# A graph-attention and expert kernel: the output projection folded into v, transposed logits, other waits for GpSimd

## The chip, the cores and the metric

One core of a Trainium2 chip. The time is the device time in microseconds of one execution, the median of several runs.

## What is computed

32 graphs of 512 nodes with 256 features; adjacency 0 or 1. Per graph a LayerNorm, masked attention with ReLU projections, an output projection, a residual; then over all 16384 rows a LayerNorm and eight experts, two of them chosen per row.

```python
v = relu(xn @ Wv + bv); q = relu(xn @ Wq + bq); k = relu(xn @ Wk + bk)
scores = q @ k.T                       # 512 x 512
att = softmax(scores * mask - NEG * (1 - mask))
x = x + relu((att @ v) @ Wo + bo)
t = layernorm(x)
logits = t @ router_w.T                # top 2 of 8, weights rw
x = x + t + sum over chosen e of rw[e] * (gelu(t @ w1[e] + b1[e]) @ w2[e] + b2[e])
```

## The kernel before, in words

It is written engine by engine: each engine has its own function (`sync_attention`, `gpsimd_attention`, `scalar_attention`, `vector_attention`, `tensor_attention`), a list of instructions in a fixed order, with semaphores between them. No scheduler moves anything; an engine that waits holds up all that stands behind in its own list. After attention come `sync_experts` to `tensor_experts`, which the change leaves alone.

**Products in three parts.** A 32-bit operand is split in `hi` (a rounded copy that ScalarE writes) and `lo` (the rest, a subtraction on VectorE, `lo_of`, L628), and `split3` (L1000 to L1002) adds three products: hi by hi, hi by lo, lo by hi. So each product on TensorE is followed by a copy on ScalarE out of the PSUM bank and a split on VectorE before the next product can read it.

**One graph on TensorE** (`graph` in `tensor_attention`): scores of four tiles of 128 nodes (each 6 products of 512 columns into banks 4 to 7), with the ranks of the routing of graph g - 2 in their midst (`route_ranks`, L1050 and L1052); v (28 products of 256 columns, four of them the bias, L1089); transposes of the probabilities P (L1098) and of the next graph's normalised x (`xnT`, L1008); the attention product, o transposed = v.T times P.T (24 products of 512 columns into banks 0 and 1); q and k of the next graph (`qk`); the transposes of the LayerNormed rows of graph g - 1 for the router (`route_in`, L1024), their logits (`route_logitsT`, then `route_logits`, L1041, which multiplies by the 16x8 matrix `fold` to add the hi and lo halves and turns the logits); the output projection in two halves (`project`, Wo by oT).

**VectorE** in a graph: times_mask (L789) and add_mask (L794, which also takes the row minimum) of each score tile, with small steps of the routing of g - 2 between them; rows of gates (L719), residual of g - 1 (L877), splits of v (L627) and P, `slots_out` (L739, the destinations for the scatters), statistics of the second LayerNorm (`stats2`: bn_stats L632, bn_aggr L636, `neg_mean` L641, `var_eps` L642) and of the first for g + 2 (`stats1`), splits of oT, q, k and xn2T, `projected` (L868), `route_choose` (L678 to L692).

**GpSimd** in a graph: half of the scatters of g - 2 (eight indirect DMAs of 128 rows per graph, L432), the root 1/sqrt(var) of the second LayerNorm (L400, L402), `apply2` (L409, the normalised rows that `route_in` reads), the other half of the scatters, ids (L416, L418), `base` (L424, x1 + rows, 1024 numbers a partition), the root of the first LayerNorm of g + 2, and `neg_of_mask` of g + 1 (L393, 2048 numbers a partition), which add_mask reads. **ScalarE** applies the first LayerNorm (`apply1`, L495, waits for that root), then the exponent of the routing (`route_exp`, L577), the exponentials of the four tiles (L542), the copies of v, P, x, oT, q and k. The SP queue loads x_norm, adj and x_res and stores x1.

In eight of the graphs' pairs one expert matrix is split as well (ScalarE L581, VectorE L884), after the even graph.

What a scatter waits for, and the loop over the graphs on GpSimd:

```python
def scatter(g, q, some=range(T)):
    wait_apart(pool, id_ready, g + 1)
    wait_apart(pool, gates_ready, g + 1)
    wait_apart(pool, slots_ready, g + 1)
```

`wait_apart` is a wait followed by an instruction that holds the place; `early(g, n)` is true for the first n graphs only.

## Time and profile before

| | us |
|---|---|
| median of 3 runs | 1530.03 (1529.74 to 1531.70) |
| the profiled execution | 1531.08 |
| its span, first to last instruction | 1529.4 |
| TensorE busy | 1433.9 (94%) |
| VectorE busy | 1224.5 (80%) |
| GpSimd busy | 991.8 (65%) |
| ScalarE busy | 929.6 (61%) |

The profile is of one execution. PE is TensorE, DVE VectorE, ACT ScalarE, POOL GpSimd, SP the queue that issues most DMAs. Busy shares are averages over the span, in which the attention graphs take the first two thirds and the experts the rest. A timeline has one row for an instruction or a run of like ones: start, duration, engine, line of the kernel, operation, destination and sources. What stands in brackets is the engine's idle time before it and what ended that. TensorE's products overlap, so the distance from start to start, not the duration, is what one costs.

### The profile page before, as it was taken

What the parts mean: (1) busy time and instruction counts of PE and PEld (TensorE: products, weight loads), DVE (VectorE), ACT (ScalarE), POOL (GpSimd) and SP (SyncE); (2) the same over time, 40 slices, a digit from 0 to 9 for tenths busy, and PEclk for the clock granted to TensorE, in tenths of its full rate; (3) what the DMA queues carried; (4) which work ended last, traced back from release to release, by engine and by line L of the source; (5) the groups of instructions that cost most, each with busy time, mean ns of one, the idle gap of its engine ahead of it and who ended that gap; (6) DMA issues with size and microseconds to landing.
All of it is one profiled execution on the core that took longest, in us unless ns stands there. A gap on an engine that the chain in (4) does not pass through costs nothing. (4 is left out here: it accounts for less than half of the span.)

```text
span 1529.4 us, 38265 instructions
## 1 busy us (share of the span) xinstructions
PE 1433.9 (94%) x9886; PEld 1283.1 (84%) x9887; DVE 1224.5 (80%) x3738; ACT 929.6 (61%) x1939; POOL 991.8 (65%) x951
## 2 busy tenths in 40 slices
PE   5999999999999999999999999589999999999992
PEld 4888888888888888888888888379999999999992
DVE  5789988988998898888889888767777767776661
ACT  4555565655556555555656555357777777777771
POOL 4254565466556646655664664768888888888886
PEclk9999999999999999999999999779999999999996
DMA  8433333433343333334334332278999888998875
GB/s 267 162 113 134 132 112 124 140 112 113 125 146 109 122 126 139 113 125 150 112 122 149 109 118 93 90 178 149 147 149 151 147 136 147 144 147 146 141 109 63
DMA packets 146291, 203.09 MB, mean 133 GB/s; under 512 B 14326, under 2 KB 103306, under 8 KB 146250
## 3 DMA queue, kind: packets, MB, share of 16 engines
q0 software_dynamic: 52560, 75.73, 28.1%
q1 hardware_dynamic: 93508, 126.77, 26.1%
q8 instruction: 15, 0.25, 0.1%
q14 instruction: 24, 0.20, 0.0%
q10 hardware_dynamic: 184, 0.15, 0.0%
HBM read 110.12 MB, written 92.48 MB: 132 GB/s over the span
## 5 line engine op out<-in xcount | busy, mean ns | idle before, releaser
L432 POOL DMA_INDIRECT rows_dram<-rows,slot x256 | 255.2, 997 | 354.8 <-DVE slot L739 275.9
L1275 POOL DMA_INDIRECT out_rows<-y,token x270 | 424.4, 1572 | 92.1 <-issue 45.7
L1410 PE MATMUL bank<-xT_hi,now 128*128 128x256 f32 x540 | 164.6, 305 | 0.0
L542 ACT ACTIVATE prob<-prob,neg_max 128x512 f32<-128x512 f32 x128 | 92.1, 720 | 102.2 <-DVE neg_max L794 102.2
L1412 PE MATMUL bank<-xT_hi,now 128*128 128x256 f32 x540 | 152.9, 283 | 0.0
L1410 PE MATMUL bank<-w_hi,h_hi 128*128 x540 | 152.5, 282 | 0.0
L1411 PE MATMUL bank<-xT_lo,now 128*128 128x256 f32 x540 | 152.5, 282 | 0.0
L1411 PE MATMUL bank<-w_lo,h_hi 128*128 x540 | 152.3, 282 | 0.0
L1412 PE MATMUL bank<-w_hi,h_lo 128*128 x540 | 151.9, 281 | 0.0
L495 ACT ACTIVATE xn<-x_norm,norm_bias,rstd 128x256 f32<-128x256 f32 x128 | 66.6, 591 | 117.3 <-POOL norm_bias L402 117.3
L628 DVE TENSOR_TENSOR qk_lo<-bank,qk_hi 128x512 fp32r<-128x512 f32 x128 | 88.1, 689 | 54.2 <-ACT bank L513 54.0
L1314 ACT ACTIVATE h_hi<-bank,b_all 128x256 fp32r<-128x256 f32 x270 | 113.3, 471 | 29.8 <-PE bank L1412 23.2
L1298 ACT CAST xT_hi<-bank 128x512 fp32r<-128x512 f32 x135 | 79.2, 586 | 75.1 <-PE bank L1426 74.5
L1378 DVE TENSOR_TENSOR h_lo<-bank,h_hi 128x512 fp32r<-128x512 f32 x135 | 92.9, 688 | 33.6 <-ACT bank L1314 31.5
L1359 DVE TENSOR_SCALAR y<-bank,gate 128x256 f32<-128x256 f32 x270 | 117.0, 475 | 1.9 <-PE bank L1412 1.9
L512 ACT ACTIVATE qk_hi<-bank,bias_qk 128x512 fp32r<-128x512 f32 x128 | 89.3, 698 | 35.8 <-PE bank L1002 31.4
L1314 ACT ACTIVATE bank<-bank,b_all 128x256 f32<-128x256 f32 x270 | 109.6, 452 | 0.0
L553 ACT CAST oT_hi<-bank 128x512 fp32r<-128x512 f32 x64 | 37.6, 587 | 116.8 <-PE bank L1002 113.2
L1368 DVE COPY token<-xrow 128x2 uint32<-128x2 uint32 x135 | 31.1, 230 | 95.4 <-DMA out_rows<-y,token 82.7
L1000 PE MATMUL bank<-qk_hi 128*128 128x512 f32 x256 | 103.6, 405 | 2.1 <-DVE qk_lo L628 2.1
L1000 PE MATMUL bank<-w_hi,v_hi 128*128 128x512 f32 x256 | 103.5, 404 | 0.9 <-DVE w_hi L628 0.9
L1304 ACT CAST now<-w_hi 128x512 fp32r x135 | 83.8, 621 | 33.1 <-issue 14.9
(217 smaller groups left out, 4953.2 us busy)
## 6 DMA issues: line engine op xcount, KB each, us to landing
xrow<-rows_dram SPq DMA_DIRECT2D x135, 272.0 KB, 3.7
adj_t<-in_adj SPq DMA_DIRECT2D x32, 1024.0 KB, 5.4
x_norm<-in_x SPq DMA_DIRECT2D x32, 512.0 KB, 3.5
x_res<-in_x SPq DMA_DIRECT2D x32, 512.0 KB, 4.1
out_rows<-x SPq DMA_DIRECT2D x32, 512.0 KB, 2.9
out_rows<-y,token POOLq DMA_INDIRECT x270
w_lo<-in_L_ffn_w SPq DMA_DIRECT2D x16, 256.0 KB, 5.9
rows_dram<-rows,slot POOLq DMA_INDIRECT x256, 2.5
```

Of the source, the lines that this page charges most:

```text
L432: pool.indirect_dma_start(rows_dram, bass.IndirectOffsetOnAxis(ap=slot[:, q, k, t:t + 1], axis=0), rows[:, q, t, :], None).then_inc(scatte ...
L512: act.activation(qk_hi[:, u, :], bank[4 + u][:], ACT.Relu, bias=bias).then_inc(qk_hi_ready, 1)
L542: act.activation(prob[:, t, :], prob[:, t, :], ACT.Exp, bias=neg_max[:, t:t + 1], scale=-1.0, accum_out=row_sum[:, t:t + 1]).then_inc(prob ...
L628: return dve.tensor_tensor(dst, src, hi.bitcast(F32), ALU.subtract)
L1000: pe.matmul(dst, a_hi, b_hi, start=start, stop=False)
L1275: pool.indirect_dma_start(out, bass.IndirectOffsetOnAxis(ap=token[:, s, t:t + 1], axis=0), y[:, s, t, :], None, compute_op=ALU.add).then_i ...
L1314: i = act.activation(h_hi[:, s % HSLOTS, c, :] if half else full, full, ACT.Gelu, bias=b1_all[:, bass.ds(e, 1), c:c + 1].rearrange("p o c ...
L1359: i = dve.tensor_scalar(y[:, s, t, :], bank[4 + s % YBANKS][:, t * D:(t + 1) * D], gate[:, s, t:t + 1], None, ALU.mult)
L1378: dve.tensor_tensor(both(h_lo[:, s % HSLOTS]), bank[2 + s % 2][:], both(h_hi[:, s % HSLOTS]).bitcast(F32), ALU.subtract).then_inc(h_lo_don ...
L1410: pe.matmul(dst, a_hi, b_hi, start=start, stop=False)
L1411: pe.matmul(dst, a_hi, b_lo, start=False, stop=False)
L1412: return pe.matmul(dst, a_lo, b_hi, start=False, stop=stop)
```

## The change

**The projection goes ahead of attention.** (P v) Wo = P (v Wo). TensorE makes v transposed for the next graph at the end of a graph (`vT`, 12 products of 512 columns, bias on ScalarE together with the ReLU, like q and k), and then, in place of v, v Wo (24 products of 256 columns, no bias). The attention product gives y at once, tile by tile: 48 products of 256 columns, P on the stationary side. `project`, oT, `bias_v` and the products with `ones` go. P is transposed tile by tile, each as soon as its exponential is done, with xnT between the third and the fourth.

**Routing on TensorE.** The logits are turned by four transposes into a bank and VectorE adds the halves as it reads them (tensor_reduce for copy, `fold` goes). The ranks take 5 instructions for 14, over a tile of zeros behind `chosen_bf`. `route_in` comes after the second attention tile, `route_logitsT` after q's first half, the logits after its second.

**VectorE.** The residual of a graph comes in the graph itself, right after `projected`, and its statistics (`stats2`) right after the residual; `route_choose` between the splits of q and those of k.

**GpSimd.** All eight scatters of a graph are issued one graph later, at the start of the graph's list. Root, apply2, ids and base wait for `shift_ready` (all four add_masks of the graph), the next root of the first LayerNorm and neg_mask for `x1_ready` (the residual of the graph). **ScalarE** does route_exp ahead of apply1, and v's and P's copies between the exponentials. **SP** loads x_res first.

```diff
@@ sync_attention: graph
+                    if not first:
+                        wait_apart(sp, x1_ready, 2 * g)
+                        sp.dma_start(x_res[:], tiles(x_rows, g)).then_inc(xres_loaded, 16)
                     if load_after:
...
-                        wait_apart(sp, x1_ready, 2 * g)
-                        sp.dma_start(x_res[:], tiles(x_rows, g)).then_inc(xres_loaded, 16)
@@ gpsimd_attention: graph
-                    if not early(g):
-                        scatter(g - 2, 1 - q, range(EARLY_TILES))
+                    if not early(g, 3):
+                        scatter(g - 3, q)
+                    wait_apart(pool, shift_ready, 4 * g + 4)
                     if not first:
                         root("2", g - 1, xn2_ready)
                         apply2(g - 1, q, pair)
-                    if not early(g):
-                        scatter(g - 2, 1 - q, range(EARLY_TILES, T))
-                    if not first:
                         write_ids(g - 1, q, pair)
+                    if last:
+                        scatter(g - 2, 1 - q)
+                    elif not first:
                         base(g - 1, q)
+                    if not last:
+                        wait_apart(pool, x1_ready, 2 * g + 2)
                     if load_after:
                         root("1", g + 2, xn_ready)
                     if not last:
-                        wait_apart(pool, shift_ready, 4 * g + 4)
                         neg_of_mask(g + 1)
@@ scalar_attention
+                def vT(g, c):
+                    act.wait_ge(vT_psum, 2 * g + c + 1)
+                    bias = bias_qkv[:, 2, c:c + 1]
+                    act.activation(vT_hi[:, c, :], bank[c][:], ACT.Relu, bias=bias).then_inc(vT_hi_ready, 1)
+                    act.activation(bank[c][:], bank[c][:], ACT.Relu, bias=bias).then_inc(vT_relu, 1)
...
+                    exp_of(0)
+                    exp_of(1)
+                    v_of(0)
+                    exp_of(2)
+                    v_of(1)
+                    probT(0)
+                    exp_of(3)
+                    probT(1)
+                    probT(2)
@@ vector_attention: graph, the second half
+                    probT(3)
                     dve.reciprocal(row_inv[:], row_sum[:]).then_inc(inv_ready, 1)
-                    if not first:
-                        stats2(g - 1, q)
                     if load_after:
                         stats1(g + 2)
...
                     projected(g, 0)
-                    if not first and not last:
-                        route_choose(g - 1)
-                    projected(g, 1)
-                    if last:
+                    residual(g, 1 - q, 0)
+                    if not first:
                         for c in range(C):
                             route_in(g - 1, c)
+                    projected(g, 1)
+                    residual(g, 1 - q, 1)
+                    stats2(g, 1 - q)
...
+                    qk(g + 1, 0)
+                    qk(g + 1, 1)
+                    if not first:
+                        route_choose(g - 1)
+                    qk(g + 1, 2)
+                    qk(g + 1, 3)
+                    for c in range(C):
+                        vT(g + 1, c)
@@ tensor_attention
-                        i = pe.matmul(bank[3][:, t * E:(t + 1) * E], logitsT[:, t * P:(t + 1) * P], fold[:], start=True, stop=True)
+                        i = pe.transpose(bank[3][:, t * 2 * E:(t + 1) * 2 * E], logitsT[:, t * P:(t + 1) * P],
+                                         ident[0:2 * E, 0:2 * E])
...
+                    pe.matmul(bank[2][:, 0:(T + 1) * E], before[:], chosen, start=True, stop=False)
+                    for s in range(1, T + 1):
+                        i = pe.matmul(bank[2][:, s * E:(T + 1) * E], ones_bf[:], chosen[:, 0:(T + 1 - s) * E], start=False, stop=(s == T))
...
+                    def attend(t):
+                        pe.wait_ge(probT_hi_ready, 4 * g + t + 1)
+                        pe.wait_ge(probT_lo_ready, 4 * g + t + 1)
+                        dst = bank[t // 2][:, (t % 2) * D:(t % 2 + 1) * D]
+                        for m in range(T):
+                            i = split3(dst, probT_hi[:, t, m * P:(m + 1) * P], probT_lo[:, t, m * P:(m + 1) * P],
+                                       v_hi[:, m, :], v_lo[:, m, :], m == 0, m == T - 1)
+                        if t % 2 == 1:
+                            i.then_inc(y_psum, 1)
...
+                    xnT(g + 1)
+                    probT(T - 1)
                     pe.wait_ge(v_lo_ready, 2 * g + 2)
...
+                    attend(0)
+                    attend(1)
                     pe.wait_ge(xnT_hi_ready, 2 * g + 4)
                     pe.wait_ge(xnT_lo_ready, 2 * g + 4)
-                    for u in range(3):
-                        qk(g + 1, u)
                     if not first:
                         route_in(g - 1, q)
-                    qk(g + 1, 3)
+                    attend(2)
+                    attend(3)
+                    qk(g + 1, 0)
                     if not first:
                         route_logitsT(g - 1)
-                    project(g, 0)
+                    qk(g + 1, 1)
                     if not first:
                         route_logits(g - 1)
-                    project(g, 1)
...
+                    qk(g + 1, 2)
+                    qk(g + 1, 3)
+                    for i in range(2):
+                        pe.wait_ge(y_ready, 4 * g + 2 * i + 2)
+                        vT(g + 1, i)
```

GpSimd's list for one graph of the loop, before (the root with `neg_mean,rstd` behind it stands twice: first for the second LayerNorm, then for the first):

```order
L432 DMA rows_dram<-rows,slot 134144x272 x4
L400 TENSOR_TENSOR rstd<-var_eps,minus_half 128x4
L402 TENSOR_TENSOR norm_bias<-neg_mean,rstd 128x4
L409 TENSOR_SCALAR rows<-x,rstd,norm_bias 128x256 x4
L432 DMA rows_dram<-rows,slot 134144x272 x4
L416 CAST rows<-id_f 128x4
L418 TENSOR_SCALAR id_f<-id_f 128x4
L424 TENSOR_TENSOR x<-x,rows 128x1024
L400 TENSOR_TENSOR rstd<-var_eps,minus_half 128x4
L402 TENSOR_TENSOR norm_bias<-neg_mean,rstd 128x4
L393 TENSOR_SCALAR neg_mask<-adj_t 128x2048
```

The same in the changed kernel, from the scatters to neg_mask:

```order
L430 DMA rows_dram<-rows,slot 134144x272 x8
L398 TENSOR_TENSOR rstd<-var_eps,minus_half 128x4
L400 TENSOR_TENSOR norm_bias<-neg_mean,rstd 128x4
L407 TENSOR_SCALAR rows<-x,rstd,norm_bias 128x256 x4
L414 CAST rows<-id_f 128x4
L416 TENSOR_SCALAR id_f<-id_f 128x4
L422 TENSOR_TENSOR x<-x,rows 128x1024
L398 TENSOR_TENSOR rstd<-var_eps,minus_half 128x4
L400 TENSOR_TENSOR norm_bias<-neg_mean,rstd 128x4
L391 TENSOR_SCALAR neg_mask<-adj_t 128x2048
```

All eight scatters now stand ahead of the roots, and none stands between apply2 and base; before the first root there is a wait for the masks, and before the second a wait for the residual.

VectorE's list from the last statistics of a graph to the routing choice, before (`oT_lo` to the logits):

```order
L628 TENSOR_TENSOR oT_lo<-bank,oT_hi 128x512 x2
L628 TENSOR_TENSOR qk_lo<-bank,qk_hi 128x512
L628 TENSOR_TENSOR qk_lo<-bank,qk_hi 128x512
L628 TENSOR_TENSOR xn2T_lo<-bank,xn2T_hi 128x512 x2
L628 TENSOR_TENSOR qk_lo<-bank,qk_hi 128x512
L628 TENSOR_TENSOR qk_lo<-bank,qk_hi 128x512
L868 SCALAR_TENSOR_TENSOR y_sb<-bank,row_inv,bo_rows 128x256 x2
L678 COPY logits<-bank 128x32
```

And in the changed kernel, from the projected tiles on (`x` is the residual's x1, `st` and `mv` the statistics of the second LayerNorm):

```order
L886 SCALAR_TENSOR_TENSOR y_sb<-bank,row_inv,bo_rows 128x256 x2
L895 SCALAR_TENSOR_TENSOR x<-y_sb,x_res 128x512
L638 TENSOR_TENSOR xn2T_lo<-bank,xn2T_hi 128x512 x2
L886 SCALAR_TENSOR_TENSOR y_sb<-bank,row_inv,bo_rows 128x256 x2
L895 SCALAR_TENSOR_TENSOR x<-y_sb,x_res 128x512
L642 BN_STATS st<-x 128x6 x4
L646 BN_AGGR mv<-st 128x2 x4
L651 TENSOR_SCALAR neg_mean<-mv 128x4
L652 TENSOR_SCALAR var_eps<-mv 128x4
L638 TENSOR_TENSOR qk_lo<-bank,qk_hi 128x512
L638 TENSOR_TENSOR qk_lo<-bank,qk_hi 128x512
L692 TENSOR_REDUCE logits<-bank 128x32
```

Residual and second statistics now stand between `y_sb` and the splits of q and k, and the splits of oT are gone; those of vT come after k's.

## Rows read from the trace of the kernel before

**Rows 1.** Timeline, TensorE, 53 and 945 us: start, us, what, [idle <-releaser].
```profile
53.29 0.40 PE L1000 MATMUL bank<-qk_hi 128*128 128x512 f32 x1
...
945.06 0.40 PE L1000 MATMUL bank<-qk_hi 128*128 128x512 f32 x1
```

**Rows 2.** Timeline of TensorE through one graph, 502.30 to 531.54 us.
```profile
502.30 0.40 PE L1000 MATMUL bank<-qk_hi 128*128 128x512 f32 x1
...
508.23 0.28 PE L1089 MATMUL bank<-bias_v,ones 128*128 128x256 f32 x1
...
511.44 0.28 PE L1002 MATMUL bank<-wv_hi,xnT_lo 128*128 128x256 f32 x1
...
514.55 0.47 PE L1000 MATMUL bank<-w_hi,v_hi 128*128 128x512 f32 x1
...
520.22 0.39 PE L1000 MATMUL bank<-xnT_hi,wq_hi 128*128 128x512 f32 x1
...
524.33 1.03 PE L1024 MATMUL bank<-ident,rows 128*128 128x128 f32 x8
...
529.03 1.05 PE L1041 MATMUL bank<-fold,logitsT 16*128 16x8 f32 x8
530.01 0.38 PE L1000 MATMUL bank<-wo_hi,oT_hi 128*128 128x256 f32 x1
...
531.54 0.40 PE L1000 MATMUL bank<-qk_hi 128*128 128x512 f32 x1
```

**Rows 3.** Windows, the same graph: busy us of PE, PEld, DVE, ACT, POOL; then clock, DMA.
```profile
502.30:531.54 29.24, 29.23 (x185) 24.85 (x184) 25.61 (x86) 18.13 (x37) 17.12 (x21) 1.00 0.38 128
```

**Rows 4.** Timeline of GpSimd, 514 to 534 us: scatters, root, neg_mask.
```profile
514.64 1.06 POOL L432 DMA_INDIRECT rows_dram<-rows,slot  x1 [8.92 <-DVE slot L739]
...
519.84 1.04 POOL L400 TENSOR_TENSOR rstd<-var_eps,minus_half 128x4 f32<-128x4 f32 x1 [0.32 <-DVE var_eps L642]
...
523.84 1.05 POOL L432 DMA_INDIRECT rows_dram<-rows,slot  x1 [0.18 <-issue]
...
531.62 1.04 POOL L400 TENSOR_TENSOR rstd<-var_eps,minus_half 128x4 f32<-128x4 f32 x1
...
533.14 1.93 POOL L393 TENSOR_SCALAR neg_mask<-adj_t 128x2048 f32<-128x2048 f32 x1 [0.20 <-issue]
```

**Rows 5.** Timeline of VectorE, 80 to 83 and 505 to 523 us.
```profile
80.22 0.19 DVE L678 COPY logits<-bank 128x32 f32<-128x32 f32 x1
...
82.39 0.87 DVE L868 SCALAR_TENSOR_TENSOR y_sb<-bank,row_inv,bo_rows 128x256 f32<-128x256 f32 x2
...
505.97 0.18 DVE L700 TENSOR_REDUCE gate_sum<-expo 128x4 f32<-128x32 f32 x1 [0.86 <-ACT expo L577]
...
510.64 0.19 DVE L719 TENSOR_TENSOR rows<-gates,gate_sum 128x32 f32<-128x32 f32 x1
...
519.49 0.17 DVE L642 TENSOR_SCALAR var_eps<-mv 128x4 f32<-128x4 f32 x1
...
521.97 1.28 DVE L628 TENSOR_TENSOR oT_lo<-bank,oT_hi 128x512 fp32r<-128x512 f32 x2
```

**Rows 6.** Timeline of GpSimd, end of the attention graphs, 945 to 975 us.
```profile
945.15 1.92 POOL L393 TENSOR_SCALAR neg_mask<-adj_t 128x2048 f32<-128x2048 f32 x1
...
970.63 1.14 POOL L432 DMA_INDIRECT rows_dram<-rows,slot  x1 [0.30 <-issue]
...
972.34 2.34 POOL L424 TENSOR_TENSOR x<-x,rows 128x1024 f32<-128x1024 f32 x1
```

**Rows 7.** Timeline of VectorE, the same stretch.
```profile
945.70 1.39 DVE L687 CAST top_at<-top_at 128x8 f32<-128x8 uint32 x1
...
971.57 1.41 DVE L632 BATCH_NORM_STATS2 st<-x 128x6 f32<-128x256 f32 x4
...
973.62 1.08 DVE L641 TENSOR_SCALAR neg_mean<-mv 128x4 f32<-128x4 f32 x1
```

**Rows 8.** DMA issues by line, the page's part 6: KB each, us to landing.
```profile
rows_dram<-rows,slot POOLq DMA_INDIRECT x256, 2.5
```

More of the change, by code:

```diff
@@ L463, in gpsimd_attention @@
                 graph(1, 0, 0)
-                with pool.Fori(1, G // 2 - 1) as i:
+                graph(2, 1, 0)
+                graph(3, 0, 1)
+                with pool.Fori(2, G // 2 - 1) as i:
                     graph(2 * i, 1, i - 1)
@@ L828, in graph @@
+                    probT(0)
                     if late:
                         slots_out(g - 2, 1 - q)
-                    for m in range(T):
-                        dve.wait_ge(probT_hi_ready, 4 * g + m + 1)
-                        lo_of(probT_lo[:, m, :], bank[4 + m][:], probT_hi[:, m, :], False).then_inc(probT_lo_ready, 1)
-                        if 1 <= m <= C and not last:
-                            xnT(g + 1, m - 1)
+                    probT(1)
+                    probT(2)
+                    if not last:
+                        for c in range(C):
+                            xnT(g + 1, c)
@@ L835, in graph @@
+                    probT(3)
                     dve.reciprocal(row_inv[:], row_sum[:]).then_inc(inv_ready, 1)
-                    if not first:
-                        stats2(g - 1, q)
                     if load_after:
                         stats1(g + 2)
-                    for c in range(C):
-                        dve.wait_ge(o_hi_ready, 2 * g + c + 1)
-                        lo_of(oT_lo[:, c, :], bank[c][:], oT_hi[:, c, :], False).then_inc(o_lo_ready, 1)
-                    if not last:
-                        for u in range(2 * C):
-                            if u == C and not first:
-                                for c in range(C):
-                                    route_in(g - 1, c)
-                            qk(g + 1, u)
@@ L903, in vector_attention @@
                 graph(G - 1, 0, last=True, load_after=False)
-                for i in range(2):
-                    residual(G - 1, 1, i)
-                stats2(G - 1, 1)
-                route_choose(G - 2)
                 def experts(some):
@@ L1068, in tensor_attention @@
                     qk(0, u)
+                for c in range(C):
+                    vT(0, c)
                 def graph(g, q, first=False, last=False):
@@ L1081, in graph @@
                         i.then_inc(score_psum, 1)
+                    if early(g, 1):
+                        pe.wait_ge(lo_made, 4)
+                    pe.wait_ge(vT_hi_ready, 2 * g + 2)
+                    pe.wait_ge(vT_lo_ready, 2 * g + 2)
                     for i2 in range(2):
-                        if not first:
-                            pe.wait_ge(y_ready, 4 * g - 2 + 2 * i2)
                         for j in range(2):
@@ new lines, in graph @@
+                    for t in range(T - 1):
+                        probT(t)
+                    if not early(g):
+                        pe.wait_ge(ranks_read, g - 1)
+                    if last:
+                        probT(T - 1)
+                        pe.wait_ge(v_lo_ready, 2 * g + 2)
+                        attend(0)
+                        route_in(g - 1, q)
+                        attend(1)
+                        route_logitsT(g - 1)
+                        attend(2)
+                        route_logits(g - 1)
+                        attend(3)
+                        return
```

199 lines of the change are left out of this document (83 added, 116 removed).

## The prediction, made before the changed kernel was run

> **What bounds the kernel now.** The page's shares of the span average over two halves, so I went on by stage. The change touches the 32 attention graphs and their two ends alone. TensorE's timeline dates the graphs by their first score product: the second starts at 53.29, the last at 945.06, so 30 graphs take 891.8 us, 29.73 each [rows 1]. One without other work, from 502.30 to 531.54, takes 29.24 [rows 2]; the mean is above that mostly because eight graphs have expert matrices to split as well. The windows view of those 29.24 us has TensorE busy for 29.23, VectorE for 25.61, ScalarE for 18.13, GpSimd for 17.12 [rows 3].
>
> TensorE never rests by that, but its fullness hides a loop that is just as long. GpSimd's first scatter waits 8.92 us for VectorE's slots; four scatters, root, apply2, four more scatters and base bring it to 531.62, where the next root starts [rows 4]. Behind that root's norm_bias stand ScalarE's LayerNorm and then its exponent, and VectorE waits 0.86 for the exponent at 505.97 [rows 5], ahead of the masks; from there it works without rest past the slots to the statistics on which the root at 519.84 waits [rows 4, 5]. By rows: 505.97 to 519.84 is 13.9, on to 531.62 it is 11.8, root to exponent are the remaining 3.5; together the 29.24. TensorE and this loop bind together.
>
> **The change, part by part.** Scattering a graph later cuts that loop: no root waits for slots of its own graph, and ScalarE finds norm_bias a graph early. What is late next is TensorE or VectorE.
>
> *TensorE's sum* per graph, in pitches (start to start) of rows 2. A 512-column product takes 0.228 (18 from 520.22 to 524.33), one of 256 takes 0.119 (27 from 508.23 to 511.44). Scores and ranks take 5.93, the ranks what is above 24 x 0.228: 0.45 for 14 small instructions. Now there are 5: I take 0.3 (bounds 0.15 and 0.45), so 5.8. v loses its four bias products: 24 x 0.119 = 2.86, was 28 x 0.119 = 3.33. The transposes, 511.56 to 514.55, take 2.99: 3.0. The attention product becomes 48 products of 256 columns, 5.8 with a switch of 0.1, where 24 of 512 took 5.67. From 520.22 to 531.54 it is 11.32, and there the projection (24 x 0.119 = 2.86) becomes vT (12 x 0.23 = 2.76); the logits, 0.98 from 529.03 to 530.01 in 8 instructions, become 4 transposes: 0.5 by the count (bounds 0.25 and 0.98); one more switch, 0.1: 10.8. Sum **28.2**, 1.0 below 29.24; 27.8 with the cheap ends.
>
> *VectorE's chain* from the scores of a graph to those of the next. Operations over 128x512 follow each other by 0.6 (two in 1.28 with the second's tail [rows 5]). The last score tile is seen at 5.95 (5.8, and 0.17 by which a product's row of 0.40 outlasts its pitch); one multiply and two mask-adds end at 7.8. The stretch from 510.64 to 521.97, 11.33 without rest, holds what still lies between in the new order: weights, places, slots, two residuals, the splits of v, P and x, both statistics [rows 5]; it has 0.2 in which GpSimd held a statistics operation: 11.1. In the chain now besides: four projected tiles (0.87 for two, 0.9 with the residual's wait for them: 1.8), xn2T's splits 1.2, the first three of q and k 1.8, the routing choice 2.17 (80.22 to 82.39) [rows 5]: 7.0. Waits for ScalarE's copies: 1.0 (v's second half is out at 8.8 and copied by 9.4, VectorE is there at 8.9; the second P copy stands behind the fourth exponential; bounds 0.5 and 1.5). The last k split and its way to TensorE 0.85, residual to statistics on its own semaphore 0.15. Sum 7.8 + 11.1 + 7.0 + 1.0 + 0.85 + 0.15 = **27.9**. vT's splits fall into the wait for the first scores. So does the expert work: 7.8, less 0.95 until vT's splits are done, less 5.3 of masks and gate steps, leaves 1.5 of rest for 1.0 of it, and the long graphs lose their surplus.
>
> *GpSimd's new waits.* Behind shift_ready stand root2, apply2, ids and base. TensorE needs apply2's rows after the second attention tile, 14.4 into the graph; they are there at 8.0 + 4.0 = 12 (root at 519.84, apply2 done by 523.84 [rows 4]). Behind x1_ready stand the next root, neg_mask and then the scatters, and here I see the cost. VectorE's last residual ends about 20.8 into the graph; call that R. The root starts 0.2 later (as 519.84 after var_eps' end at 519.66) and neg_mask 1.5 after the root (531.62, 533.14) [rows 4, 5], for 1.92 [rows 6]: from R + 1.7 to R + 3.6. VectorE goes from the residual straight into the statistics of the same tile, and neg_mean comes 2.05 after their first operation, at R + 2.06. It is of the kind that GpSimd holds up: it took 1.08 and ended with GpSimd's base (973.62 + 1.08 = 974.70; 972.34 + 2.34 = 974.68), and a cast begun 0.55 into a neg_mask took 1.39, to 947.09, neg_mask to 947.07 [rows 6, 7]. So VectorE stands until R + 3.6, **1.4 us in every graph** beyond the operation's own 0.17 (var_eps, its like, at 519.49 [rows 5]; bounds: nothing, if neg_mean gets in first; 1.9, a whole neg_mask). Nothing hides that: the splits on which the next scores wait stand behind it. 27.9 + 1.4 = **29.3**.
>
> The Trainium skill, page "SBUF — State Buffer", section "SBUF: two separate sides", has a port pair of VectorE and GpSimd locked for a whole instruction, the loser fully blocked, which speaks against neg_mask at this place; the two pairs of rows above agree to 0.02 us.
>
> *Off the path.* The x_res load goes ahead of x_norm and adj on SP's queue, behind a residual long done, and is wanted 17 us later. bias_v, fold and the ReLU in v's split go at no price on the path; ScalarE's vT passes, 1.4 more than oT's copies, fit 18.13 of 29 us [rows 3].
>
> *The ends.* vT of graph 0 comes ahead of the first scores, 2.8, mostly beside the splits for which these wait: +1 (0 to 3). In the last graph oT and the projection no longer stand between product and residual: statistics close at 974.7 now, 29.6 after the start [rows 1, 7]; I get the last tile at 22, then 0.9, 0.7 and 2.2, so 25.8, and base no longer delays the root behind them by 0.7: -4.5 (-2 to -7).
>
> **Sum.** 30 x 29.3 = 879.0: -12.8; +1 and -4.5: -16.3. The profiled execution took 1531.08: 1514.8. The median of the runs is 1.05 lower, so **1514**. With the chain at 28.8 to 29.9 its own range is 1499 to 1532.
>
> **Rivals.**
> 1. *Not held.* If neg_mask comes 0.4 later than reckoned, neg_mean goes first and TensorE's 28.2 binds, VectorE's 27.9 beside it: 846, so -45.8 - 3.5, 1481 by the median; 1472 where the cheap ends leave 27.9. For it: the margin is a third of a microsecond. Against: GpSimd is idle at that moment and both start from the same residual, so it goes alike in all graphs. Chance 0.17.
> 2. *The surplus stays.* If the expert splits don't fit the rest before the masks, the 0.49 by which the 30 graphs exceed 29.24 in the mean stays: +14.6, 1529. Against: 1.5 of rest for 1.0 of work. 0.08.
> 3. *Scatters held, slower.* All eight now run in one piece, 1.3 each (four from 514.64 to 519.84 [rows 4]), from 24.5 to 34.9, into the next graph's mask-adds; they land 2.5 later [rows 8], 8.1 into that graph. apply2 wants them at 9.6, and base, ending at 14.8, must be over before the first statistics close at 16.4. Held by more than 1.5 + 1.6 = 3.1 us a graph, base runs into these, and VectorE is held twice. With a mask-add of 0.6 in front of each, 4.8, that is 1.7 a graph: 1514 + 51 = 1565; at most base's 2.34: 1584. Against: a scatter beside two residuals took 1.14 and 0.30 of gap [rows 6], 0.14 more than 1.3, and 8 x 0.14 = 1.1 stays below. 0.12.
> 4. The change may do less than it says: four transposes as dear as eight small products (0.98) leave TensorE 28.7, still below 29.3, and the forecast stands.
>
> The Trainium skill, same page, box on the "DVE blocks DMA" trap, has GpSimd unable to write descriptors while VectorE holds the pair in a two-port mode; that would feed rival 3, and the row of 1.14 shows little of it.
>
> **The numbers.** Forecast 0.63, rivals 1 to 3 0.17, 0.08 and 0.12. A measurement of this kernel tells 0.2%, 3 us, from no change: 1527 to 1533. Below lie rival 1 and most of the forecast (0.57): 0.74; within, the rest of the forecast's upper part (0.05) and rival 2: 0.13; above, rival 3 and the forecast's edge (0.01): 0.13. The range 1472 to 1533 leaves out rival 3 and the low edge of rival 1. The likeliest is 1514.
>
> **What would show it.** Score starts 29.3 apart in all graphs; neg_mean of the second statistics at some 1.5 us, ending with neg_mask; TensorE waiting about 1.1 for the last k split; no wait of GpSimd at slots, none of ScalarE at norm_bias. Wrong if the starts are 28 apart and neg_mean keeps 0.17 (rival 1), if scatters follow each other by over 1.7 (rival 3), or if ScalarE's copies and not the hold make the chain long.

## The result, and the profile after

The changed kernel takes 1514.1 us (1513.0 to 1515.0, 4 runs), the kernel before in the same comparison 1529.9: a ratio of 0.9895, with a 95% interval from 0.9878 to 0.9912. The profiled execution took 1515.0, its span is 1513.3. On the page VectorE's share has risen, TensorE's has fallen:

```profile
span 1513.3 us, 37872 instructions
PE 1382.6 (91%) x9726; PEld 1244.0 (82%) x9727; DVE 1236.5 (82%) x3736; ACT 974.3 (64%) x2002; POOL 987.7 (65%) x951
```

The first score products of the second graph, of one in the middle and of the last, from TensorE's timeline (they answer to [rows 1, 2]):

```profile
54.93 0.47 PE L1014 MATMUL bank<-qk_hi 128*128 128x512 f32 x1 [0.66 <-DVE qk_lo L638]
...
728.31 0.47 PE L1014 MATMUL bank<-qk_hi 128*128 128x512 f32 x1 [1.66 <-DVE qk_lo L638]
...
931.55 0.39 PE L1014 MATMUL bank<-qk_hi 128*128 128x512 f32 x1
```

30 graphs now take 876.6 us, 29.22 each, where they took 891.8. From the fifth graph on they lie 29.26 to 29.38 apart, those with expert matrices too, so rival 2 did not come; only the last of the 30, which has no root ahead of neg_mask and whose neg_mean takes 0.17, takes 27.47. The bracket says what ends the wait of TensorE ahead of a graph: VectorE's last k split. The windows view of the graph that ends at 728.31 answers to [rows 3]: TensorE has 1.65 us of rest in it, VectorE 0.79 more work than before.

```profile
699.04:728.31 29.27, 27.62 (x177) 23.64 (x178) 26.40 (x86) 18.20 (x37) 17.05 (x21) 1.00 0.39 128
```

Where VectorE's time goes shows in the timelines of VectorE and GpSimd around the second statistics of that graph:

```profile
719.12 0.69 DVE L895 SCALAR_TENSOR_TENSOR x<-y_sb,x_res 128x512 f32<-128x512 f32 x1
719.85 1.41 DVE L642 BATCH_NORM_STATS2 st<-x 128x6 f32<-128x256 f32 x4
721.41 0.38 DVE L646 BATCH_NORM_AGGREGATE mv<-st 128x2 f32<-128x6 f32 x4 [0.15 <-DVE st L642]
721.89 1.61 DVE L651 TENSOR_SCALAR neg_mean<-mv 128x4 f32<-128x4 f32 x1
723.40 0.16 DVE L652 TENSOR_SCALAR var_eps<-mv 128x4 f32<-128x4 f32 x1
723.47 1.28 DVE L638 TENSOR_TENSOR qk_lo<-bank,qk_hi 128x512 fp32r<-128x512 f32 x2
...
720.16 1.03 POOL L398 TENSOR_TENSOR rstd<-var_eps,minus_half 128x4 f32<-128x4 f32 x1 [6.26 <-DVE x L895]
...
721.55 1.92 POOL L391 TENSOR_SCALAR neg_mask<-adj_t 128x2048 f32<-128x2048 f32 x1
```

The end of the residual (719.12 and 0.69) lets GpSimd go; root and neg_mask follow, neg_mask from 721.55 to 723.47. neg_mean, four numbers in each partition, begins 0.34 after neg_mask and ends with it: 1.61 where its like, var_eps, takes 0.16. I call that the hold. In 28 of the 56 statistics between 100 and 900 us (all the second ones) neg_mean is stretched so, by 40.5 us together; no other operation of VectorE is stretched there but the cast of the slots in every other graph, by 0.1. Scatters follow each other by 1.27 and GpSimd waits at no slots; ScalarE does not wait for norm_bias.

At the end, base of the last graph but one, which the change puts behind the last second application, meets the cast of the slots (VectorE turns the destinations of the scatters into integers; answers to [rows 6, 7]):

```profile
963.50 2.35 POOL L422 TENSOR_TENSOR x<-x,rows 128x1024 f32<-128x1024 f32 x1
...
963.86 2.02 DVE L754 CAST slot<-slot_f 128x8 uint32<-128x8 f32 x1
```

From the last graph's start to the end it takes 581.8 us, before 584.3.

### The profile page after: what moved, and what is told of

It reads as the page before. It is cut to its first block and busy times, and to the rows that moved or that the text cites. A ratio compares the mean times of both kernels' runs of the same rounds, so it can differ in the third digit from the quotient of the medians.

```text
span 1513.3 us, 37872 instructions
## 1 busy us (share of the span) xinstructions
PE 1382.6 (91%) x9726; PEld 1244.0 (82%) x9727; DVE 1236.5 (82%) x3736; ACT 974.3 (64%) x2002; POOL 987.7 (65%) x951
## 3 DMA queue, kind: packets, MB, share of 16 engines
q0 software_dynamic: 52560, 75.73, 27.9%
## 5 line engine op out<-in xcount | busy, mean ns | idle before, releaser
L398 POOL TENSOR_TENSOR rstd<-var_eps,minus_half 128x4 f32<-128x4 f32 x64 | 66.1, 1034 | 313.7 <-DVE x L895 187.8
L510 ACT ACTIVATE qk_hi<-bank,bias_qkv 128x512 fp32r<-128x512 f32 x128 | 88.1, 688 | 162.5 <-PE bank L1016 162.5
L1014 PE MATMUL bank<-v_hi,w_hi 128*128 128x256 f32 x512 | 148.0, 289 | 0.0
L1016 PE MATMUL bank<-v_hi,w_hi 128*128 128x256 f32 x512 | 142.4, 278 | 0.0
L1015 PE MATMUL bank<-v_lo,w_hi 128*128 128x256 f32 x512 | 142.3, 278 | 0.0
L803 DVE SCALAR_TENSOR_TENSOR prob<-bank,adj_t 128x512 f32<-128x512 f32 x128 | 88.5, 692 | 28.9 <-PE bank L1016 24.6
L1014 PEld LDWEIGHTS bank<-qk_hi 128*128 128x128 f32 x256 | 48.0, 188 | 69.5 <-issue 61.1
```

Source lines behind the costliest of these rows:

```text
L1014: pe.matmul(dst, a_hi, b_hi, start=start, stop=False)
L1015: pe.matmul(dst, a_hi, b_lo, start=False, stop=False)
L1016: return pe.matmul(dst, a_lo, b_hi, start=False, stop=stop)
```

## The experiments

All are compared with the kernel before (1529.4 to 1530.2 us in these comparisons). "A graph" is the mean of the 30 graphs from the second start to the last.

| kernel | time, us | ratio, 95% interval | a graph, us |
|---|---|---|---|
| before | 1529.9 | 1 | 29.73 |
| changed | 1514.1 | 0.9878 to 0.9912 | 29.22 |
| e1, mask after statistics | 1515.5 | 0.9886 to 0.9926 | 29.36 |
| e2, mask before root | 1499.2 | 0.9783 to 0.9816 | 28.81 |
| e3, before + scatters later | 1506.7 | 0.9835 to 0.9868 | 28.87 |
| e4, changed, scatters back | 1889.6 | 1.2337 to 1.2378 | 41.23 |
| e5, e2 + split scatters | 1475.9 | 0.9636 to 0.9668 | 27.97 |
| e6, changed + split scatters | 1515.7 | 0.9896 to 0.9929 | 29.23 |
| e7, changed, no wait for residual | 1468.7 | 0.9591 to 0.9623 | 27.82 |
| e8, e3 + routing edits | 1485.2 | 0.9695 to 0.9728 | 28.20 |
| e9, e7, no wait for masks | 1486.2 | 0.9693 to 0.9726 | 28.36 |
| e10, e7, base last in tail | 1480.2 | 0.9661 to 0.9694 | 27.83 |
| e11, changed, products for logits | 1518.6 | 0.9910 to 0.9943 | 29.32 |
| e12, e7, products for logits | 1479.0 | 0.9655 to 0.9687 | 28.08 |

**e1: neg_mask behind neg_mean.**

```diff
@@ gpsimd_attention: graph (the changed kernel)
                     if not last:
+                        wait_apart(pool, var_ready["2"], g + 1)
                         neg_of_mask(g + 1)
```

> The changed kernel, in which GpSimd also waits for var_eps of the second statistics before neg_mask, so that neg_mask starts after neg_mean instead of beside it. Theory (neg_mean is held by neg_mask and nothing else bounds the graph at 29.3): neg_mean falls from 1.61 to about 0.17 us, TensorE's wait for the last k split from 1.67 to under 0.4, the distance of two graphs from 29.3 to 27.8 to 28.1, the time to 1472 to 1482 us. Rival (the graph is bound elsewhere, by ScalarE's copies or by the two-operand splits that neg_mask then meets): the distance stays above 29.0, the time 1505 or more.

The hold on the second statistics is gone, and the time is not: 1515.5. The timelines of GpSimd and VectorE in one of its long graphs (it starts at 696.80, the next 31.61 later):

```profile
711.13 2.17 POOL L407 TENSOR_SCALAR rows<-x,rstd,norm_bias 128x256 f32<-128x256 f32 x4 [4.83 <-DMA rows_dram<-rows,slot]
...
714.30 2.40 DVE L896 SCALAR_TENSOR_TENSOR x<-y_sb,x_res 128x512 f32<-128x512 f32 x1
...
722.58 0.17 DVE L652 TENSOR_SCALAR neg_mean<-mv 128x4 f32<-128x4 f32 x1
```

neg_mean at 722.58 is free. But neg_mask now waits 1.0 us behind the root for var_eps, and with it the scatters come late: those of the graph before begin 2.6 us ahead of this graph's start (694.22), in the changed kernel 4.6 (723.76, 728.31). apply2 waits 4.83 us for them to land, base comes late and holds a residual for 2.40 (own time 0.69). Between 100 and 900 us, such holds of 1.2 to 1.7 stand on 15 residuals, and holds of 2.1 to 2.2 on neg_mean or var_eps of the first statistics in 6 other graphs. Three graphs in the middle in which none of these is held take 28.0 to 28.1, the distance that the theory gave to all. My theory missed by this: the place of neg_mask also sets the place of the scatters, and theirs that of base.

**e2: neg_mask earlier.**

```diff
@@ gpsimd_attention: graph (the changed kernel)
+                    if not last:
+                        neg_of_mask(g + 1)
                     if load_after:
                         root("1", g + 2, xn_ready)
-                    if not last:
-                        neg_of_mask(g + 1)
```

> The changed kernel with neg_mask ahead of the root of the first statistics instead of behind it, so that it starts 1.4 us earlier against the same work of VectorE. Theory (a hold lasts to the end of neg_mask): neg_mask ends at about the time at which neg_mean is due, neg_mean takes 0.2 to 0.6 us, the distance of graphs is 27.9 to 28.4, the time 1474 to 1490 us. Rival (any neg_mask beside the second statistics costs the same, their first operations included): distance 29.0 or more, time over 1505.

1499.2: between the two. Graphs alternate, 27.8 to 27.9 and, mostly, 29.4 to 30.4. neg_mean of the second statistics takes 0.21 to 0.25 in both kinds. Here is a long one (597.02 to 626.44) in the timelines of GpSimd, VectorE and SP; the last row is GpSimd's second application in the short one behind it:

```profile
604.15 0.99 POOL L430 DMA_INDIRECT rows_dram<-rows,slot  x1 [0.30 <-issue]
...
610.59 2.17 POOL L407 TENSOR_SCALAR rows<-x,rstd,norm_bias 128x256 f32<-128x256 f32 x4 [3.98 <-DMA rows_dram<-rows,slot]
...
613.26 2.40 POOL L422 TENSOR_TENSOR x<-x,rows 128x1024 f32<-128x1024 f32 x1
...
614.29 1.92 DVE L895 SCALAR_TENSOR_TENSOR x<-y_sb,x_res 128x512 f32<-128x512 f32 x1
...
604.08 0.37 SPq L330 DMA_DIRECT2D adj_t<-in_adj  x1
...
636.74 2.17 POOL L407 TENSOR_SCALAR rows<-x,rstd,norm_bias 128x256 f32<-128x256 f32 x4 [0.84 <-DMA rows_dram<-rows,slot]
```

The last scatter is issued in the same moment as the 1 MB load of the adjacency (604.08 by SP's queue), and its rows move only when most of that is through: from 605.0 to 608.4 us the load's queue moves 0.74 MB and the scatter's nothing. The DMA view of 608 to 609 us (queue, packets, MB, share of 16 engines):

```profile
q1 hardware_dynamic: 195, 0.39, 100.5%
q0 software_dynamic: 6, 0.02, 5.3%
```

From the end of its issue to apply2 it is 5.4 us (605.14 to 610.59); in the short graph the last scatter is issued 1.0 us ahead of the adjacency load (632.43, 633.40), and it is 3.3. Behind a short graph the next scatters begin later: 2.2 us ahead of the next start (594.79, 597.02), behind a long one 3.0 (623.46, 626.44). So long and short alternate.

**e3: the scatters alone, in the kernel before.**

```diff
@@ gpsimd_attention: graph (the kernel before)
-                    if not early(g):
-                        scatter(g - 2, 1 - q, range(EARLY_TILES))
+                    if not early(g, 3):
+                        scatter(g - 3, q)
                     if not first:
                         root("2", g - 1, xn2_ready)
                         apply2(g - 1, q, pair)
-                    if not early(g):
-                        scatter(g - 2, 1 - q, range(EARLY_TILES, T))
...
+                    if last:
+                        scatter(g - 2, 1 - q)
```

> The kernel before with one part of the change: the eight scatters issued one graph later, in one piece at the head of GpSimd's list, which waits for no slots of the graph before. Theory (the surplus over TensorE's own work comes from GpSimd's wait for the slots, which puts off neg_mask and the masks): 30 graphs fall from 891.8 to 876 to 883 us, the time to 1514 to 1522. Rival (the surplus has another cause): the time stays within 2 us of 1530.

1506.7: one part of the change gains 22.9 us, more than the whole. Graphs lie 28.85 to 29.01 apart from the third on, those with expert work too, 866.0 for the 30, below the 876 to 883 of the theory, and TensorE has no rest (windows view of 291 us):

```profile
600.00:891.00 291.00, 291.00 (x1837) 250.75 (x1836) 254.47 (x868) 169.85 (x342) 182.41 (x202) 1.00 0.38 129
```

**e4: the scatters back to where they were in time, in the changed kernel.**

```diff
@@ gpsimd_attention: graph (the changed kernel)
-                    if not early(g, 3):
-                        scatter(g - 3, q)
+                    if not early(g):
+                        scatter(g - 2, 1 - q)
...
-                    if last:
-                        scatter(g - 2, 1 - q)
-                    elif not first:
+                    if not first and not last:
                         base(g - 1, q)
```

> The changed kernel with the scatters where they were in time: of the graph two before, at the head of GpSimd's list, so that it waits for the slots again before it takes the root of the second statistics. Theory (the loop slots, scatters, root, second application, base, root, neg_mask, add_mask, slots): eight scatters of 1.27 us, 11 us of GpSimd's other work and 7.2 us from the first add_mask to the slots make 28.6 us or more; with holds of VectorE by GpSimd at other places than now the distance is 28.6 to 30.0, the time 1495 to 1535. Rival (the lag of the scatters does not matter, the hold of neg_mean by neg_mask alone sets the graph): 29.3 and 1514, with neg_mean still at 1.6 us.

1889.6, 41.2 a graph: a loop it is, but a longer one than mine. GpSimd's timeline, and the waits view of 623 to 665 us (waiter, releaser: total, times, longest):

```profile
634.99 1.07 POOL L430 DMA_INDIRECT rows_dram<-rows,slot  x1 [16.58 <-DVE slot L752]
```

```profile
PE bank L1044 <- POOL rows L407: 11.4, 1, 11.4
```

In the new order route_in stands among the attention products. With the scatters ahead of apply2, TensorE waits 11.4 us for its rows, and with it wait the residual, the next neg_mask and the next slots. I had left TensorE out of the loop. A smaller part is TensorE's clock: it falls in that rest, and when the rows are there it is granted 0.52 of full speed, so for most of the time the lower of its two levels (windows view of 648 to 652 us); route_in takes 1.59 from start to start there, in the changed kernel 0.79.

```profile
648.00:652.00 4.00, 3.11 (x15) 3.14 (x16) 1.20 (x2) 1.18 (x2) 3.40 (x5) 0.52 0.00 0
```

With the scatters at this place, the new order costs far more than it gives.

**e5 and e6: four of the eight scatters into GpSimd's rest behind base.** e6 has this edit alone, e5 also the exchange of e2.

```diff
@@ gpsimd_attention: graph (the changed kernel)
                     if not early(g, 3):
-                        scatter(g - 3, q)
+                        scatter(g - 3, q, range(T // 2, T))
...
                     elif not first:
                         base(g - 1, q)
+                        if not early(g):
+                            scatter(g - 2, 1 - q, range(T // 2))
```

> The changed kernel with neg_mask ahead of the root (as in the run with the mask before the root) and with the first four of the eight scatters issued a graph earlier, right behind base, where GpSimd idles 3.8 to 5.8 us for the residual. Theory (what kept the run with the mask before the root at 28.8 a graph is the last scatter landing behind the adjacency load, so that apply2 and base came 3 us late and base held the residual for 1.2 us in every other graph): apply2 starts less than 1 us after norm_bias in all graphs, no residual is held, the distance is 27.7 to 28.0 in all graphs, the time 1468 to 1477 us. Rival (the alternation of 27.8 and 29.4 has another cause, such as the two row buffers): the alternation stays, 1495 or more.

> The changed kernel with the first four of the eight scatters issued a graph earlier behind base, and neg_mask left behind the root of the first statistics. Theory (in the changed kernel neg_mask's hold of neg_mean sets the graph, and the scatters' place is free): neg_mean stays at 1.6 us, the distance at 29.3, the time within 3 us of 1514. Rival (the scatters' place alone is what costs): 1500 or less.

Both nearly as expected. e5 takes 1475.9; the alternation shrinks to 27.86 and 28.14, and no residual is stretched (a cast of the routing choice is, in 14 graphs, by 0.25, and the cast of the slots by 0.1). e6 takes 1515.7, with neg_mean at 1.54 to 1.68 in the graphs that have a root and a neg_mask. The two kernels differ only in the order of root and neg_mask, so this pair shows best what the hold costs: 1.26 us a graph, 40 us in all. In e5 (GpSimd's and VectorE's timelines) neg_mask starts right behind the residual and ends 0.20 after neg_mean begins:

```profile
688.74 1.92 POOL L391 TENSOR_SCALAR neg_mask<-adj_t 128x2048 f32<-128x2048 f32 x1 [1.08 <-DVE x L897]
...
690.46 0.23 DVE L653 TENSOR_SCALAR neg_mean<-mv 128x4 f32<-128x4 f32 x1
```

In the changed kernel, then, the place of the scatters does not count; it counts once neg_mask has moved.

**e7: without the wait for the residual.**

```diff
@@ gpsimd_attention: graph (the changed kernel)
-                    if not last:
-                        wait_apart(pool, x1_ready, 2 * g + 2)
                     if load_after:
                         root("1", g + 2, xn_ready)
```

> The changed kernel without GpSimd's new wait for the residual: root and neg_mask follow as soon as the first statistics are there, some 3.3 us earlier, and so do the scatters. Theory (the hold is a matter of where neg_mask falls): neg_mask then runs from 17.9 to 19.8 us into the graph, ends before neg_mean (22.8) is due, and neg_mean takes 0.2 us; what is left is whether it holds the first residual at 17.3. If not, the distance is 27.7 to 28.0 and the time 1468 to 1478; if the residual is held to neg_mask's end (1.5 to 1.9 us more), 29.0 to 29.4 and 1508 to 1517. Rival (the wait for the residual is what makes the change faster): over 1520.

1468.7, the fastest of all and 45 us below the changed kernel; graphs 27.8 to 27.95 apart, but for the first and the last of the 30 (27.5). GpSimd's and VectorE's timelines (the graph starts at 719.75):

```profile
736.28 1.03 POOL L398 TENSOR_TENSOR rstd<-var_eps,minus_half 128x4 f32<-128x4 f32 x1 [1.55 <-DVE var_eps L650]
...
737.86 1.92 POOL L391 TENSOR_SCALAR neg_mask<-adj_t 128x2048 f32<-128x2048 f32 x1
740.05 1.41 POOL L430 DMA_INDIRECT rows_dram<-rows,slot  x1 [0.28 <-issue]
...
737.01 0.69 DVE L893 SCALAR_TENSOR_TENSOR x<-y_sb,x_res 128x512 f32<-128x512 f32 x1
737.62 1.28 DVE L636 TENSOR_TENSOR xn2T_lo<-bank,xn2T_hi 128x512 fp32r<-128x512 f32 x2
738.82 0.86 DVE L884 SCALAR_TENSOR_TENSOR y_sb<-bank,row_inv,bo_rows 128x256 f32<-128x256 f32 x2
739.83 0.69 DVE L893 SCALAR_TENSOR_TENSOR x<-y_sb,x_res 128x512 f32<-128x512 f32 x1
...
742.60 0.17 DVE L649 TENSOR_SCALAR neg_mean<-mv 128x4 f32<-128x4 f32 x1
```

neg_mask now lies from 737.86 to 739.78, between the two residuals, beside splits and products that read a PSUM bank and keep their time (1.28, 0.86). neg_mean is 0.17. The scatters begin 7.5 us ahead of the next graph's start (740.05, 747.58), in the changed kernel 4.6 (723.76, 728.31), and are out well before the adjacency load.

**e8: the routing edits alone, on top of e3.**

```diff
@@ tensor_attention: route_logits, route_ranks (e3)
-                        i = pe.matmul(bank[3][:, t * E:(t + 1) * E], logitsT[:, t * P:(t + 1) * P], fold[:], start=True, stop=True)
+                        i = pe.transpose(bank[3][:, t * 2 * E:(t + 1) * 2 * E], logitsT[:, t * P:(t + 1) * P],
+                                         ident[0:2 * E, 0:2 * E])
...
+                    pe.matmul(bank[2][:, 0:(T + 1) * E], before[:], chosen, start=True, stop=False)
+                    for s in range(1, T + 1):
+                        i = pe.matmul(bank[2][:, s * E:(T + 1) * E], ones_bf[:], chosen[:, 0:(T + 1 - s) * E], start=False, stop=(s == T))
```

> The kernel before with the scatters a graph later (which ran at 28.86 us a graph with TensorE never idle) and with the two routing edits of the change: the logits by four transposes instead of four products, the ranks by five products instead of fifteen. Projection and order of the work as before. Theory (that kernel is bound by TensorE's own sum, and the routing edits take 0.98 to 0.34 and 0.45 to 0.14 us): 0.6 to 0.95 us a graph less, the time 1478 to 1488 us. Rival (VectorE's chain of 28 or the reduction in place of a copy takes over at once): less than 0.3 us a graph, 1498 or more.

1485.2; without expert work graphs lie 27.99 apart for 28.86, 0.87 less (with it, every other one still takes 28.8). The logits take 0.64 less on TensorE and the ranks 0.23, so where TensorE is the bound, its savings come through whole. In the long graphs it is not: there it waits for a late exponential.

**e9: without the wait for the masks, too.**

```diff
@@ gpsimd_attention: graph (e7)
-                    wait_apart(pool, shift_ready, 4 * g + 4)
                     if not first:
                         root("2", g - 1, xn2_ready)
...
                     if not last:
+                        wait_apart(pool, shift_ready, 4 * g + 4)
                         neg_of_mask(g + 1)
```

> The kernel without the wait for the residual, in which GpSimd does not wait for the four masks before the root of the second statistics either (it waits for them where the kernel before did, ahead of neg_mask). Theory (the wait for the masks keeps the second application, 2.2 us, and base, 2.4 us, out of VectorE's two-operand work): the scatters end about 1.8 us into the graph, so that the application falls from 3.4 to 5.6 and base from 6 to 8.4 us, on add_mask (due at 3.7, 5.3, 6.6, 7.2 us) and on the routing's weights; masks end 1.5 us or more later, TensorE waits for the last exponentials, the distance goes from 27.8 to 28.5 to 30.0, the time to 1490 to 1535. Rival (add_mask, a custom instruction, is not held, or the masks have that much slack): the distance stays below 28.0, the time at 1466 to 1475.

1486.2, 17.5 slower than e7; graphs 28.1 apart, 28.5 with expert work. The direction is that of the theory, the size below its range. GpSimd's and VectorE's timelines show the second application at 3.67 for 2.17 and a slot cast at 0.69; of the mask-adds between 100 and 900 us only 34 of 112 are stretched by 0.1 or more, by 0.25 at most. Beside the masks it is rather GpSimd that waits for VectorE.

```profile
737.83 3.67 POOL L407 TENSOR_SCALAR rows<-x,rstd,norm_bias 128x256 f32<-128x256 f32 x4 [0.30 <-POOL norm_bias L400]
...
742.09 2.39 POOL L422 TENSOR_TENSOR x<-x,rows 128x1024 f32<-128x1024 f32 x1
...
743.82 0.69 DVE L752 CAST slot<-slot_f 128x8 uint32<-128x8 f32 x1
```

The rest of the trace says what lengthens these graphs. The stretch of the masks ends in a wait that VectorE has anyway, for ScalarE's second copy of v: VectorE splits that half 9.42 us into the graph in e7 and in e9, and comes to the slot cast at 10.75 in both. There base holds it, to its own end (744.48), for 0.69 to 0.71 where the cast takes 0.18 to 0.28 in e7 (graphs without expert work), and all that follows comes 0.25 to 0.28 later, neg_mean at 23.1 for 22.85. TensorE still waits for VectorE's last k split, 0.4 to 0.5. So base does the harm, but on the slot cast and not on the masks that the theory named.

**e10: base last in the tail.**

```diff
@@ gpsimd_attention: the end (e7)
-                base(G - 2, 0)
                 scatter(G - 2, 0)
                 scatter(G - 1, 1)
+                base(G - 2, 0)
                 base(G - 1, 1)
```

> The kernel without the wait for the residual, with base of the last graph but one issued behind the sixteen last scatters instead of ahead of them. Theory (in the tail base holds the cast of the slots for 1.85 us, and the scatters and the experts' rows stand behind that cast): the cast takes 0.2 us, the first scatter of the tail comes 2 to 2.5 us earlier, the span shortens by 1.5 to 2.5 us. Rival (the rows of the experts wait for something else, or base then holds the start of the experts): the span within 0.7 us of 1465.9 or longer.

A miss: 1480.2, 11.5 slower than e7. The cast of the slots is free (0.17 for 2.02), the first tail scatter comes 31.9 after the last graph's start, 1.9 earlier. But SP's queue holds the store of that graph's output, which waits for base, ahead of the first loads of the experts' rows. SP's timeline and TensorE's first transposes of these rows, in e10:

```profile
944.72 0.39 SPq L333 DMA_DIRECT2D out_rows<-x  x1
948.07 7.35 SPq L1259 DMA_DIRECT2D xrow<-rows_dram  x4
...
950.86 1.08 PE L1447 MATMUL bank<-ident,xrow 128*128 128x128 f32 x4 [16.18 <-DMA xrow<-rows_dram]
```

and in e7:

```profile
919.32 0.39 SPq L333 DMA_DIRECT2D out_rows<-x  x1
935.97 7.70 SPq L1259 DMA_DIRECT2D xrow<-rows_dram  x4
...
938.83 1.09 PE L1447 MATMUL bank<-ident,xrow 128*128 128x128 f32 x4 [4.55 <-DMA xrow<-rows_dram]
```

From the last graph's start (888.49 and 886.42) the experts begin 62.4 and 52.4 us later: 10 us lost for 1.9 gained.

**e11 and e12: the logits by products again,** in the changed kernel and in e7: the first edit of e8, undone.

> The changed kernel with the logits by four products with the folding matrix again (0.98 us on TensorE for 0.34). Theory (the changed kernel is bound by VectorE's chain with the held neg_mean; TensorE waits 1.67 us in each graph): the wait falls to about 1.0, distance 29.3, time within 3 us of 1514. Rival (TensorE's sum counts): 0.6 us a graph more, 1532.

> The kernel without the wait for the residual, with the logits by four products with the folding matrix again. Theory (without the hold TensorE is busy 99 per cent and bounds the graph): 0.5 to 0.7 us a graph more than 27.82, the time 1484 to 1490. Rival (VectorE's chain bounds it at 27.8 as well, and the same edit is free): 1472 or less.

e11: 1518.6; graphs 0.1 longer, and TensorE's wait falls from 1.66 to some 1.0, nearly as the theory has it (4.5 us against the 3 it allowed). e12: 1479.0, 0.26 a graph more, less than I expected; the price itself is as expected, by TensorE's timeline 0.98 from the first of these products to the next product, and in e7 0.35 for the transposes:

```profile
720.36 1.05 PE L1062 MATMUL bank<-fold,logitsT 16*128 16x8 f32 x8
721.34 0.50 PE L1013 MATMUL bank<-xnT_hi,wk_hi 128*128 128x512 f32 x1
```

```profile
741.16 0.42 PE L1061 MATMUL bank<-ident,logitsT 16*128 16x16 f32 x4
741.51 0.50 PE L1012 MATMUL bank<-xnT_hi,wk_hi 128*128 128x512 f32 x1
```

In e12 TensorE has no rest. So e7 has a rest of some 0.63 - 0.22 = 0.4 us a graph on TensorE (28.05 to 27.83 without expert work): VectorE's chain bounds it at 27.8, TensorE's own sum is 28.05 - 0.63 = 27.4.

## Why the prediction was right, and where it was not

1. **The hold, the step that decides: right.** neg_mean was to stand 1.4 us beyond its own time in every graph, to neg_mask's end; it stands 1.45. The places are right too: neg_mask starts 1.74 after the residual's end (1.7 by the forecast), neg_mean 2.08 (2.06). With the hold in place the distance does not care where the scatters lie (e6); with root and neg_mask exchanged there and nothing else (e5) it falls from 29.2 to 28.0, and with neg_mask moved further ahead (e7) to 27.8. The unheld chain was to be 27.9 and is 27.8. Rival 1, which needed neg_mean to get in first, came in none of the 30 graphs that have a root and a neg_mask behind the residual.

   Start and end of the hold agree with the Trainium skill, page "SBUF — State Buffer", section "SBUF: two separate sides": whichever of the two engines starts first has the shared ports for the whole instruction. By its words work of VectorE with two inputs from SBUF also counts; the stretched residuals of e1 and e2 bear that out, and the splits that read PSUM in e7 show none of it.

2. **The loop through the slots: right in mechanism, too small.** I let it cut the ordinary graph from 29.24 to the next bound, and put the 0.49 above it down to expert work. e3 takes off 0.86 a graph with this edit alone, expert graphs included, so the surplus was the loop's as well. And TensorE's 29.23 busy of 29.24 [rows 3] was not its sum: the same products take 28.87 in e3. The difference stands in the transposes, 2.99 in the kernel before [rows 2] and 2.61 in e3: small waits inside rows that count as busy, most likely for late masks. So where the prediction let TensorE and the loop bind together, the loop bound alone.

3. **TensorE's sum: 28.2 predicted, 27.4 by the runs** (e12). Scores and ranks take 5.79 as reckoned, the transposes 2.54 (for 3.0: the waits just named), the attention product 5.65 (5.8), the logits 0.35 (0.5), v 2.80 (2.86). It was not the bound, so the time does not show it; TensorE's wait does, at 1.66 instead of 1.1.

4. **The ends: mis-sized, and the total partly luck.** The start costs 1.6 where I took 1; but one profile does not fix this term, for the first score product, at 27.39 here and 26.21 before, comes between 24.6 and 27.0 in the ten kernels made from the changed one. The tail gives 2.6 where I took 4.5. Two things are late there. The last attention tile comes 23.5 us into the last graph, not 22: TensorE rests 2.59 for xn2T's split, and then its granted clock is 0.50, the lower level, from 950.5 to 953.9. And base, moved by the change, holds the slot cast by 1.85. The 30 graphs take 876.6 for 879.0, as the last of them is not held and the first three lie 28.95 to 29.21 apart. So the errors cancel: 1.64 - 15.15 - 2.6 = -16.1 for -16.3, and that the total fits to 0.2 us is luck; the 29.3 of a graph is not.

5. **Rival 3** did not come in the changed kernel: scatters keep 1.27. Its end, base late on a two-operand operation or on the first statistics, came in e1 and e2, by another way: the scatters landed late, beside the adjacency load.

What the change is worth, part by part, added in this order: the scatters a graph later give 23 us (e3), the routing edits 21.5 more (e8, 1485.2). The projection ahead of attention with its new order adds nothing to that without either wait of GpSimd (e9, 1486.2), and 16.5 with the wait for the masks (e7, 1468.7). The wait for the residual takes 45 back, and so the change ends at 15.8. e7 is the version to keep: 0.9607 of the kernel before (0.9591 to 0.9623). No run has the projection without the rest of the new order, so their shares stay open.

## What to carry to other kernels

A wait that orders GpSimd against VectorE fixes not only what it is meant to keep apart but where everything behind it falls; look up what VectorE does during the next long GpSimd instruction, and put that beside work that reads PSUM. Judge a saving by the engine that ends last in the graph: the logits by transposes take 0.63 us a graph off TensorE (0.35 for 0.98); that came through whole in e8, to 0.26 in e7 and to 0.1 in the changed kernel. Before moving an instruction, read the in-order queues that wait for it: in e10 a store behind one moved base cost some 10 us for the 1.9 that the move gained.

## What the runs showed of the hardware

- An operation of VectorE on four numbers in a partition waits 1.3 to 1.5 us for the end of a GpSimd instruction of 1.92, in 30 of 30 graphs; bn_stats and bn_aggr in e5 (1.41 and 0.38 for four) and the splits that read PSUM in e7 (1.28 for two) keep their time beside the same instruction.
- It goes the other way too: four applications took 3.67 for 2.17 beside masks in e9, and the issue of the first scatter 1.41 in e7, where it is 1.07 in the changed kernel; the last 0.47 of a residual lay beside it. The Trainium skill, page "SBUF — State Buffer", box on the "DVE blocks DMA" trap, tells of such a stall for VectorE's two-port modes, in which GpSimd cannot write descriptors; here the operation beside the issue was a residual, with two inputs from SBUF.
- From the end of the last scatter's issue to the instruction that waits for its rows it went from 3.3 to 5.4 us when the 1 MB load from another queue was issued in the same moment (e2).
- After a rest of 11.4 us TensorE ran at the lower granted clock (0.52 over 648 to 652 us in e4).
